# Attention on eight cores: values of two key blocks in every second step, units of maxima one and three in turn

## The chip, the cores and the metric

The kernel runs on the eight cores of one Trainium2 chip. Two cores share one of the four batches; within a batch both compute the whole attention and each keeps its half of the output features. The metric is the device time of the slowest core in microseconds (us). Timings and profiles are of whole executions; a profile is shown for the slowest core, here core 4.

## What is computed

One decoder layer. The change touches only its second part, the cross-attention of 1024 queries over 1024 keys in 16 heads of 32 features, in float32:

```python
def _L0_xattn_ref(q, k, v, mask, W_q, b_q, W_k, b_k, W_v, b_v, W_o, b_o):
    qh, kh, vh = proj(q, W_q, b_q), proj(k, W_k, b_k), proj(v, W_v, b_v)   # (B, 16, 1024, 32)
    scores = jnp.einsum('bhqd,bhkd->bhqk', qh, kh) / jnp.sqrt(jnp.float32(D_K))
    scores = jnp.where(m == 0, jnp.float32(NEG_INF), scores)
    attn = jax.nn.softmax(scores, axis=-1)
    context = jnp.einsum('bhqk,bhkd->bhqd', attn, vh)
    context = context.transpose(0, 2, 1, 3).reshape(B, S, D_MODEL)
    return context @ W_o.T + b_o

x = x + _L0_attn_ref(_layernorm(x), ...)
x = x + _L0_xattn_ref(_layernorm(x), ctx_1024, ctx_1024, mask, ...)
x = x + _L0_ffn_ref(_layernorm(x), ...)
```

## The kernel before

`cross_attention` works in eight groups g: four stacks of four heads, each with two halves of the queries (512 columns). A group has eight key blocks of 128 keys, so the main loop on TensorE runs over n = 0 to 63, with block kb = n mod 8 of group g = n // 8.

Five kinds of work meet there. Each engine's order is written out by hand, and every engine runs its own list in order; semaphores hold an instruction, and all that stands behind it, until what it waits for is done.

- `scores(n, heads)` (L1333): one matmul for each head of a block, keys by 512 queries, into one of only two PSUM banks, `ps_s[h % 2]`. It waits until ScalarE has read that bank two heads earlier (`exp_set`). A step issues the four heads of block n+1 as two pairs, with other work between the pairs.
- ScalarE's exponential (L1271) reads that bank and writes the probabilities into `pt`, which has four slots, one for each of four blocks. It waits for the values of the block four earlier (`pv_mm`) and for the pair sums that read the slot (`pair_set`).
- `values(g, kb)` (L1375): four matmuls with 32 columns each, one per head, accumulated over a group in `ps_ctx`; each is recorded as two, so a block has eight rows (x8). `sums(n)` (L1387): the same shape with ones, on the sum of two blocks that GpSimd has added (`pair_sums`, L1050), so once in two steps.
- `score_rows(g, u)` (L1359): a unit of maxima, two matmuls of queries by 1024 keys into `ps_max[u % 2]`, from which VectorE takes the maximum of each row (L1120, `maximum`). It waits until the maximum of the unit two before is taken (`c_max`): only two units can be in flight. There are 16 units to a group, and they run about a group and a half ahead of the scores. In the loop they come two to a step, for n = 0 to 51; after that there are none left.
- `maxima_transposed(g)` (L1365), at n = 8g - 3 (`turned_at`): turns the maxima of group g. ScalarE (L1240) and VectorE (L1125, `maxima_by_rows`) copy them out, SyncE stores them to HBM and loads them as two rows of the queries, and the first scores of group g wait for that load (`m_rows_in`). The unit u = 2 of the next group waits for L1125 (`mt_evac`).

VectorE's list for a step is: the sums of the last group copied out at step i = 2 (L1131), `maxima_by_rows` where due, the maxima of the step's units, then at i = 3 to 6 one of four parts of a reciprocal (L1137). In the last group all four parts come at i = 2. GpSimd multiplies by the reciprocal (L1057, `normalised`) ahead of the last pair of a group, in the last group ahead of the second.

The list of a step on TensorE, before: scores of two heads; values of block n-1; in odd steps one sum; the transposition where due; scores of the two other heads; two units of maxima. After the loop come the values of the last block and the output projection (L1437).

Of the kernel before, what the change touches and what calls it, by code (L numbers as in the profile page):

```python
# [36 lines left out]
def wait(eng, s, value):  # L37

    if not isinstance(value, int) or value > 0:
        eng.wait_ge(s, value)  # L40
# [727 lines left out]
def cross_attention(nc, x1, mask, ahead, ahead_in, below, bq, bk, bv, q_hi, q_lo, k_hi, k_lo, m_rows, wo, bo, gw1,  # L768
# [3 lines left out]


    _, S, DIM = x1.shape
    DK = 32
    HT = P // DK
    NTILE = DIM // P
    KT = NTILE
    KB = S // P
# [4 lines left out]
    NHALF = 2 * NTILE  # L784
    SCALE = DK ** -0.5
    MASK_ROW, MAX_ROW, ROWS = 3 * DK, 3 * DK + 2, 3 * DK + 4
    UNITS = HT * QB
    PARTS = 4
    STACKS = 2
    PAIRS = KB // 2  # L790
# [15 lines left out]
    LEADS = (2, 2, 2, 1, 1)  # L806
    evacuated = lambda i: 1 + sum(of[0] == PRODUCTS[i][0] for of in PRODUCTS[:i])
    ex = ExitStack()
    with ex:
# [74 lines left out]

        def units_at(n):

            before = lambda n: min(UNITS + sum(LEADS) + 2 * n, UNITS * NHALF)
            return [divmod(u, UNITS) for u in range(before(n), before(n + 1))]

        def turned_at(n):  # L890

            return [g for g in range(1, NHALF) if n == KB * g - 3]
# [6 lines left out]
        def _(sp):  # L899
# [12 lines left out]
            def load_first_keys():  # L912
                for h in range(NG):
                    stored(sp, JOBS.index(("k", 0, h)))
                for i, (_, k) in enumerate(stacked):
                    at = slice(i * DK, (i + 1) * DK)
                    sp.dma_start(ks[0][at, :, :].bitcast(F32), rows(k, 0)).then_inc(first_in, 16)

            def load_first_queries(half, loaded):
                stored(sp, JOBS.index(("q", 0, half)))  # L920
                n = slice(half * QH, (half + 1) * QH)
                for i, (q, _) in enumerate(stacked):
                    at = slice(i * DK, (i + 1) * DK)
                    sp.dma_start(qs[0][at, :, n].bitcast(F32), rows(q, 0)[:, :, n]).then_inc(loaded, 16)
# [155 lines left out]
        def _(dve):  # L1080
# [85 lines left out]
            for n in range(KB * NHALF):  # L1166
                g, i = divmod(n, KB)
                if i == 2 and g:
                    summed(g - 1)
                for of in turned_at(n):  # L1170
                    maxima_by_rows(of)
                for of, u in units_at(n):
                    maximum(of, u)
                if g == NHALF - 1 and i == 2:
                    for part in range(PARTS):
                        inverses(g - 1, part)
                elif 3 <= i < 3 + PARTS and 0 < g < NHALF - 1:
                    inverses(g - 1, i - 3)
# [117 lines left out]
        def _(pe):  # L1296
            def free(i):

                if i >= 0:
                    pe.wait_ge(evac[PRODUCTS[i][0]], evacuated(i))  # L1300
# [24 lines left out]
            def scores(n, heads):  # L1325

                g, kb = divmod(n, KB)
                t, half = divmod(g, 2)
                if kb == 0 and heads[0] == 0:
                    pe.wait_ge(m_rows_in, 16 * g + 16)  # L1330
                for h in heads:
                    wait(pe, exp_set, HT * n + h - 1)
                    pe.matmul(ps_s[h % 2][:, :], ks[t % STACKS][0:ROWS, h, kb * P:(kb + 1) * P],  # L1333
                              qs[t % STACKS][0:ROWS, h, half * QH:(half + 1) * QH], start=True, stop=True
                              ).then_inc(s_mm, 1)

            def score_rows(g, u):

                t, half = divmod(g, 2)
                h, qb = divmod(u, QB)  # L1340
                if u == 0:
                    if g == 0:
                        pe.wait_ge(first_in, 96)
                        pe.wait_ge(rows_set[0], 2)
                        pe.wait_ge(xt_set, NG * TT)
                    elif g == 1:
                        pe.wait_ge(second_in, 48)
                    elif half == 0:
                        pe.wait_ge(stack_in[t % 2], 96 * ((t + 1) // 2))
                        pe.wait_ge(rows_set[1], 2)  # L1350
                    else:
                        pe.wait_ge(half_in[t % 2], 48 * ((t + 1) // 2))
                    pe.wait_ge(mask_rows, HT * min(t + 1, STACKS))
                if u == (0 if g == 1 else 2):
                    wait(pe, mt_evac, min(g, NHALF))
                wait(pe, c_max, UNITS * g + u - 1)
                q = slice(half * QH + qb * P, half * QH + (qb + 1) * P)
                for n in range(2):
                    i = pe.matmul(ps_max[u % 2][:, n, :], qs[t % STACKS][0:MAX_ROW, h, q],  # L1359
                                  ks[t % STACKS][0:MAX_ROW, h, n * 512:(n + 1) * 512], start=True, stop=True)  # L1360
                i.then_inc(c_mm, 1)

            def maxima_transposed(g):
                pe.wait_ge(c_max, UNITS * (g + 1) + (1 if 0 < g < NHALF - 1 else 0))
                pe.transpose(ps_max[0][:, 0, 0:P], neg_max[:, g % 2, :], ident[:, :]).then_inc(mt_mm, 1)  # L1365

            def values(g, kb):
                t = g // 2
                if kb == 0:
                    wait(pe, raw_set, g)  # L1370
                    if g == 0:
                        free(22)
                for h in range(HT):
                    pe.wait_ge(exp_set, HT * (KB * g + kb) + h + 1)
                    last = pe.matmul(ps_ctx[h * DK:(h + 1) * DK, :], vs[:, t, kb, h * DK:(h + 1) * DK],  # L1375
                                     pt[:, kb % 4, h, :], start=kb == 0, stop=kb == KB - 1)
                last.then_inc(pv_mm, 1)

            def sums(n):

                pe.wait_ge(pair_set, n + 1)
                if n % PAIRS == 0:
                    wait(pe, sum_set, n // PAIRS)
                    if n == 0:
                        free(23)
                for h in range(HT):
                    last = pe.matmul(ps_sum[h * DK:(h + 1) * DK, :], ones[:, :], pt_pair[:, n % 2, h, :],  # L1387
                                     start=n % PAIRS == 0, stop=n % PAIRS == PAIRS - 1)
                last.then_inc(sum_mm, 1)
# [8 lines left out]
            u = 0  # L1398
# [15 lines left out]
            for n in range(KB * NHALF):  # L1414
                if n + 1 < KB * NHALF:
                    scores(n + 1, range(HT // 2))
                if n:
                    values(*divmod(n - 1, KB))
                if n % 2 and n > 1:
                    sums((n - 3) // 2)  # L1420
                for g in turned_at(n):
                    maxima_transposed(g)
                if n + 1 < KB * NHALF:
                    scores(n + 1, range(HT // 2, HT))
                for g, u in units_at(n):
                    score_rows(g, u)

            def output(tiles):
                for u in tiles:
                    wait(pe, x2_set, u - 3)  # L1430
                    if u == 0:
                        pe.wait_ge(wo_in, 16)
                        pe.wait_ge(mt_evac, NHALF)
                    for k in range(KT):
                        if k == KT - 1:
                            pe.wait_ge(norm_set, NHALF - 1 + u // TT)
                        i = pe.matmul(mbank[u % 4], att[:, k, u * P:(u + 1) * P], wo_s[:, k, :], start=k == 0,  # L1437
                                      stop=k == KT - 1)
                    i.then_inc(o_mm, 1)
# [18 lines left out]
            def gate_products(g):  # L1458
                pe.wait_ge(gw_set, 1)
                pe.wait_ge(xt_lo_set, (g + 1) * TT)  # L1460
                for t in range(KT):
# [5 lines left out]
                                          start=k == 0 and n == 0, stop=k == KT - 1 and n == 2)  # L1467
                    i.then_inc(gate_mm, 1)

            values(NHALF - 1, KB - 1)  # L1470
            output(range(2))
            sums(PAIRS * NHALF - 1)
# [320 lines left out]
```

## Time and profile before

| | |
|---|---|
| median of three runs | 963.05 us (962.23 to 964.03) |
| the profiled execution, its own time | 963.46 us |
| its span on the slowest core (core 4) | 961.7 us |
| spans of all cores | 948.5 to 961.7 us |
| main loop of the attention, first scores to first output product, core 4 | 485.3 to 721.2 us |
| TensorE busy, whole span | 851.8 us (89%) |
| VectorE, ScalarE, GpSimd busy, whole span | 599.6, 349.2, 363.5 us |

An engine's busy share is an average over stages with different limits. What binds in the loop is read from the order of TensorE's instructions in time, start to start, with the waits noted behind them. In such a row the first number is the start in us from the span's start, the second the time from the first start of the group to its last end; the ends of matmuls are modelled and overlap the next start, so distances are taken between starts. Square brackets give the engine's idle time ahead of the row and what ended it. "PEld" is a weight load, "PE" a matmul.

### The profile page before, as it was taken

Reading aid. Unit: us, or ns where it says so; the run is one execution under the profiler, and the core shown is the slowest. Engines: PE = TensorE matmul, PEld = TensorE weight load, DVE = VectorE, ACT = ScalarE, POOL = GpSimd, SP = SyncE. Lnnn points to the kernel's source line nnn. Section 1 sums busy time; section 2 is a strip of 40 time slices with the busy share of each in tenths; the row PEclk is TensorE's granted clock in tenths of the full one; section 3 lists DMA queues with packets and bytes.
Section 4 is the critical chain, followed back from the end, with each engine's and each line's share of the span. In section 5 each row is a group of like instructions: output and inputs, shape, how many; then the busy total and the mean of one; then the engine's idle time right before and its main releaser. Section 6 shows DMA issues by size and latency. Waiting matters only on the chain. (4 is left out here: it accounts for less than half of the span.)

```text
span 961.7 us, 15744 instructions; the slowest of 8 cores (948.5 to 961.7 us)
## 1 busy us (share of the span) xinstructions
PE 851.8 (89%) x6188; PEld 514.3 (53%) x6188; DVE 599.6 (62%) x961; ACT 349.2 (36%) x626; POOL 363.5 (38%) x210
## 2 busy tenths in 40 slices
PE   3999998778888888788999999999889856999997
PEld 3777887555555543434444444444324644666664
DVE  6433300778888834826646877787415439999992
ACT  2232331343333310300256656666651332433331
POOL 3121110444554411640245579666763011212120
PEclk9999999699999999899989999999999987999999
DMA  7111100910000016370275330600009239999921
GB/s 193 64 44 44 44 1 10 276 47 25 25 25 24 25 34 175 95 188 24 76 188 188 71 65 2 132 2 2 3 18 307 123 106 326 339 345 341 356 104 44
DMA packets 30378, 108.22 MB, mean 113 GB/s; under 512 B 7456, under 2 KB 7840, under 8 KB 28256
## 3 DMA queue, kind: packets, MB, share of 16 engines
q1 hardware_dynamic: 30304, 107.21, 36.4%
q8 instruction: 50, 0.82, 0.4%
q14 instruction: 24, 0.20, 0.1%
HBM read 95.53 MB, written 11.67 MB: 111 GB/s over the span
## 5 line engine op out<-in xcount | busy, mean ns | idle before, releaser
L1120 DVE TENSOR_REDUCE c_neg_max<-c_ps_max 128x1 f32<-128x1024 f32 x128 | 150.1, 1215 | 65.3 <-PE c_ps_max L1359 64.6
L1271 ACT ACTIVATE c_pt<-c_ps_s 128x512 f32<-128x512 f32 x256 | 139.1, 595 | 79.0 <-PE c_ps_s L1333 67.2
L1050 POOL TENSOR_TENSOR c_pt_pair<-c_pt 128x2048 f32<-128x2048 f32 x32 | 146.0, 4572 | 41.9 <-ACT c_pt L1271 41.9
L1538 DVE SCALAR_TENSOR_TENSOR c_f_tw<-c_f_tw,f_g 128x512 f32<-128x512 f32 (+1 forms) x192 | 128.5, 730 | 0.4
L1333 PE MATMUL c_ps_s<-c_qs,c_ks 100*128 100x512 f32 x256 | 95.4, 446 | 8.0 <-ACT c_pt L1271 5.6
L1586 POOL TENSOR_TENSOR c_f_tw<-c_f_tw 128x768 f32<-128x768 f32 x16 | 32.8, 2050 | 144.6 <-ACT c_f_tw L1601 144.6
L1359 PE MATMUL c_ps_max<-c_ks,c_qs 98*128 98x512 f32 x256 | 77.8, 424 | 9.6 <-DVE c_neg_max L1120 4.8
L1333 PEld LDWEIGHTS c_ps_s<-c_qs,c_ks 100*128 100x128 f32 x256 | 44.3, 191 | 77.2 <-ACT c_pt L1271 57.4
L295 PE MATMUL t_bank<-t_xnt_hi,t_w_hi 128*128 128x512 f32 x192 | 76.5, 398 | 3.6 <-DVE kq L241 2.1
L295 PE MATMUL t_bank<-t_xnt_lo,t_w_hi 128*128 128x512 f32 x192 | 76.0, 396 | 0.0
L295 PE MATMUL t_bank<-t_xnt_hi,t_w_lo 128*128 128x512 f32 x192 | 75.9, 395 | 0.0
L1630 PE MATMUL f_bank<-c_f_xnt_hi,f_w_hi 128*128 128x512 f32 x128 | 54.8, 428 | 19.0 <-DVE f_w_lo L1543 19.0
L1375 PE MATMUL c_ps_ctx<-c_pt,c_vs 128*32 128x512 f32 x512 | 69.0, 611 | 0.0
L718 PE MATMUL a_ps_y<-a_wo_s,a_o_s 128*128 128x512 f32 x128 | 65.5, 615 | 0.9 <-DVE a_xs L540 0.9
L1359 PEld LDWEIGHTS c_ps_max<-c_ks,c_qs 98*128 98x128 f32 x256 | 48.8, 195 | 29.7 <-DVE c_neg_max L1120 7.7
L167 POOL TENSOR_TENSOR t_w_lo<-t_stage,t_w_hi 128x1024 fp32r<-128x1024 f32 x12 | 28.7, 2392 | 93.9 <-ACT t_w_hi L250 93.9
L241 DVE SCALAR_TENSOR_TENSOR kq<-kq,t_bank 128x512 f32<-128x512 f32 x32 | 21.6, 686 | 57.8 <-ACT kq L278 57.7
L1640 PE MATMUL f_bank<-f_u,f_w 128*128 128x512 f32 x128 | 57.4, 592 | 0.0
L485 DVE TENSOR_REDUCE a_zmax<-a_za 128x8 f32<-128x512 f32 (+1 forms) x32 | 21.6, 674 | 50.4 <-PE a_za L631 50.2
L1630 PE MATMUL f_bank<-c_f_xnt_lo,f_w_hi 128*128 128x512 f32 x128 | 51.8, 405 | 0.0
L1630 PE MATMUL f_bank<-c_f_xnt_hi,f_w_lo 128*128 128x512 f32 x128 | 51.8, 404 | 0.0
L1020 POOL TENSOR_TENSOR c_wo_s<-c_x_s 128x512 fp32r<-128x512 f32 x16 | 20.4, 1278 | 78.6 <-ACT c_x_s L1225 78.5
(189 smaller groups left out, 1480.5 us busy)
## 6 DMA issues: line engine op xcount, KB each, us to landing
c_f_tw<-in_tw SPq DMA_DIRECT2D x16, 3456.0 KB, 22.9
t_stage<-in_wqkv SPq DMA_DIRECT2D x12, 512.0 KB, 4.1
c_ks<-k_hi SPq DMA_DIRECT2D x8, 512.0 KB, 7.0
c_qs<-q_hi SPq DMA_DIRECT2D x16, 256.0 KB, 11.2
t_xin<-in_x SPq DMA_DIRECT2D x4, 512.0 KB, 8.5
a_xs<-in_x SPq DMA_DIRECT2D x8, 256.0 KB, 2.7
a_wo_s<-in_wo SPq DMA_DIRECT2D x8, 256.0 KB, 6.9
ahead<-in_ctx_t SPq DMA_DIRECT2D x1, 2048.0 KB, 13.7
```

Of the source, the lines that this page charges most:

```text
L295: i = pe.matmul(out, left(a, t), right(b, t), start=t == 0 and n == 0, stop=t == KT - 1 and n == 2)
L718: i = pe.matmul(ps_y[:, :], o_s[:, k % OB, j, :], wo_s[:, j // 2, j % 2, :], start=j == 0, stop=j == NJ - 1)
L1050: pool.tensor_tensor(pt_pair[:, n % 2, :, :], pt[:, (i - 1) % 4, :, :], pt[:, i % 4, :, :], ALU.add).then_inc(pair_set, 1)
L1120: dve.tensor_reduce(neg_max[:, g % 2, u:u + 1], ps_max[u % 2][:, :, :].rearrange("p t n -> p (t n)"), AX.X, ALU.max, negate=True).then_inc ...
L1271: act.activation(pt[:, i % 4, h, :], ps_s[h % 2][:, :], ACT.Exp, scale=SCALE).then_inc(exp_set, 1)
L1333: pe.matmul(ps_s[h % 2][:, :], ks[t % STACKS][0:ROWS, h, kb * P:(kb + 1) * P], qs[t % STACKS][0:ROWS, h, half * QH:(half + 1) * QH], start ...
L1359: i = pe.matmul(ps_max[u % 2][:, n, :], qs[t % STACKS][0:MAX_ROW, h, q], ks[t % STACKS][0:MAX_ROW, h, n * 512:(n + 1) * 512], start=True, ...
L1375: last = pe.matmul(ps_ctx[h * DK:(h + 1) * DK, :], vs[:, t, kb, h * DK:(h + 1) * DK], pt[:, kb % 4, h, :], start=kb == 0, stop=kb == KB - 1)
L1538: dve.scalar_tensor_tensor(out=of[:, 0, :], in0=of[:, e + 1, :], scalar=g_s[:, e:e + 1], in1=of[:, 0, :], op0=ALU.mult, op1=ALU.add).then_ ...
L1586: pool.tensor_tensor(tw_s[f % RING][:, E - 1, :], tw_s[f % RING][:, E - 1, :], tw_s[f % RING][:, E, :], ALU.add).then_inc(pair_set, 1)
L1630: i = pe.matmul(bank[4 + GPB * (f % 2) + h][:, :], (w_hi, w_lo)[wp][:, f % SPLIT, t * P:(t + 1) * P], (xnt_hi, xnt_lo)[xp][:, t, h * GT:(h ...
L1640: i = pe.matmul(bank[k * GPB + h][:, :], w2[:, f % SPLIT, k * P:(k + 1) * P], u[:, f % 2, h * GT:(h + 1) * GT], start=f == 0, stop=f == FT ...
```

## The change

On TensorE the values of blocks n-2 and n-1 are issued together in every even step, with one sum behind them; an odd step has no values and no sum. The sum of a pair of blocks comes one step later than before. The units of maxima, two in each step before, are one in an even step and three in an odd one; in an odd step the first of the three stands between the two pairs of scores, where the values stood. VectorE's list follows the same `units_at`. Where a transposition is due (always in an odd step), it now stands behind that first unit, while on VectorE `maxima_by_rows` stays ahead of the unit's maximum. After the loop the values of block 62 and a sum are added ahead of those of block 63. No instruction is added or taken away in all.

```diff
         def units_at(n):
-            before = lambda n: min(UNITS + sum(LEADS) + 2 * n, UNITS * NHALF)
+            before = lambda n: min(UNITS + sum(LEADS) + 2 * n - n % 2, UNITS * NHALF)
             return [divmod(u, UNITS) for u in range(before(n), before(n + 1))]
...
             for n in range(KB * NHALF):
                 if n + 1 < KB * NHALF:
                     scores(n + 1, range(HT // 2))
-                if n:
+                units = units_at(n)
+                if n % 2 == 0 and n:
+                    values(*divmod(n - 2, KB))
                     values(*divmod(n - 1, KB))
-                if n % 2 and n > 1:
-                    sums((n - 3) // 2)
+                    if n > 2:
+                        sums((n - 4) // 2)
+                elif units:
+                    score_rows(*units.pop(0))
                 for g in turned_at(n):
                     maxima_transposed(g)
                 if n + 1 < KB * NHALF:
                     scores(n + 1, range(HT // 2, HT))
-                for g, u in units_at(n):
+                for g, u in units:
                     score_rows(g, u)
...
+            values(NHALF - 1, KB - 2)
+            sums(PAIRS * NHALF - 2)
             values(NHALF - 1, KB - 1)
             output(range(2))
             sums(PAIRS * NHALF - 1)
```

## Rows read from the trace of the kernel before

**Rows 1.** Busy time by stretch: us, PE, PEld, DVE, ACT, POOL, PEclk, DMA, GB/s.
```profile
686.00:721.00 35.00, 30.08 (x167) 9.27 (x166) 6.03 (x8) 21.38 (x40) 24.37 (x8) 1.00 0.07 14
```
**Rows 2.** Timeline of TensorE, a period of two steps in the third group.
```profile
554.99 0.73 PE L1333 MATMUL c_ps_s<-c_qs,c_ks 100*128 100x512 f32 x2
555.56 1.09 PE L1359 MATMUL c_ps_max<-c_ks,c_qs 98*128 98x512 f32 x4
556.49 0.68 PE L1333 MATMUL c_ps_s<-c_qs,c_ks 100*128 100x512 f32 x2
557.09 1.06 PE L1375 MATMUL c_ps_ctx<-c_pt,c_vs 128*32 128x512 f32 x8
558.09 0.73 PE L1333 MATMUL c_ps_s<-c_qs,c_ks 100*128 100x512 f32 x2
...
560.20 1.07 PE L1375 MATMUL c_ps_ctx<-c_pt,c_vs 128*32 128x512 f32 x8
561.08 1.04 PE L1387 MATMUL c_ps_sum<-c_pt_pair,c_ones 128*32 128x512 f32 x8
562.05 0.73 PE L1333 MATMUL c_ps_s<-c_qs,c_ks 100*128 100x512 f32 x2
```
**Rows 3.** Timeline of all engines: two units and the maxima taken from them.
```profile
526.37 1.09 PE L1359 MATMUL c_ps_max<-c_ks,c_qs 98*128 98x512 f32 x4
...
527.04 2.35 DVE L1120 TENSOR_REDUCE c_neg_max<-c_ps_max 128x1 f32<-128x1024 f32 x2 [1.71 <-PE c_ps_max L1359]
```
**Rows 4.** Timeline of all engines, where no units are left.
```profile
681.86 0.74 PE L1333 MATMUL c_ps_s<-c_qs,c_ks 100*128 100x512 f32 x2
...
682.40 2.27 ACT L1271 ACTIVATE c_pt<-c_ps_s 128x512 f32<-128x512 f32 x4 [0.65 <-PE c_ps_s L1333]
...
683.05 0.99 PE L1333 MATMUL c_ps_s<-c_qs,c_ks 100*128 100x512 f32 x2 [0.45 <-ACT c_pt L1271]
683.54 0.19 PEld L1333 LDWEIGHTS c_ps_s<-c_qs,c_ks 100*128 100x128 f32 x1 [0.30 <-ACT c_pt L1271]
...
683.97 1.06 PE L1375 MATMUL c_ps_ctx<-c_pt,c_vs 128*32 128x512 f32 x8
```
**Rows 5.** Groups of instructions in the loop (485 to 722 us), costs of one.
```profile
L1050 POOL TENSOR_TENSOR c_pt_pair<-c_pt 128x2048 f32<-128x2048 f32 x32 | 146.0, 4572 | 41.9 <-ACT c_pt L1271 41.9
...
L1120 DVE TENSOR_REDUCE c_neg_max<-c_ps_max 128x1 f32<-128x1024 f32 x105 | 123.2, 1214 | 52.8 <-PE c_ps_max L1359 52.1
...
L1137 DVE RECIPROCAL c_inverse<-c_sum_s 128x128 f32<-128x128 f32 x28 | 25.7, 934 | 0.0
...
L1057 POOL TENSOR_TENSOR c_att<-c_raw,c_inverse 128x512 f32<-128x512 f32 x7 | 9.0, 1290 | 30.5 <-DVE c_inverse L1137 30.5
...
L1131 DVE COPY c_sum_s<-c_ps_sum 128x512 f32<-128x512 f32 x7 | 4.8, 682 | 12.3 <-PE c_ps_sum L1387 12.3
```
**Rows 6.** Timeline of all engines at a transposition of maxima.
```profile
539.92 0.33 PE L1365 MATMUL c_ps_max<-c_ident,c_neg_max 128*128 128x128 f32 x1
...
540.28 0.27 ACT L1240 ACTIVATE c_max_t<-c_ps_max 16x128 fp32r<-16x128 f32 x1 [1.33 <-PE c_ps_max L1365]
...
540.58 0.28 DVE L1125 TENSOR_TENSOR c_max_t<-c_ps_max,c_max_t 16x128 fp32r<-16x128 f32 x1 [0.18 <-ACT c_max_t L1240]
...
540.91 1.19 PE L1359 MATMUL c_ps_max<-c_ks,c_qs 98*128 98x512 f32 x4 [0.20 <-DVE c_max_t L1125]
...
541.95 0.62 PE L1333 MATMUL c_ps_s<-c_qs,c_ks 100*128 100x512 f32 x2
```
**Rows 7.** Timeline of TensorE: start and end of the stretches compared.
```profile
498.66 0.72 PE L1333 MATMUL c_ps_s<-c_qs,c_ks 100*128 100x512 f32 x2
...
690.92 0.72 PE L1333 MATMUL c_ps_s<-c_qs,c_ks 100*128 100x512 f32 x2 [1.20 <-DMA c_qs<-m_rows]
...
717.80 0.73 PE L1333 MATMUL c_ps_s<-c_qs,c_ks 100*128 100x512 f32 x2
...
721.18 4.13 PE L1437 MATMUL c_ps_max<-c_wo_s,c_att 128*128 128x512 f32 x9
```

## The prediction

> **What bounds the kernel now.** The loop of the attention runs from 498.66 us (the first point at which both orders have done the same work) to the first output product at 721.18 us [rows 7]. I read TensorE's order in time first, because it is the list that the change rewrites. A period of two steps takes 562.05 - 554.99 = 7.06 us [rows 2]. Start to start: scores of two heads to what follows 0.57; two units of maxima 0.93, so 0.46 each; scores, held a little, to values 0.60; values to scores 1.00; values to the sum 0.88; sum to scores 0.97. No gap stands in these rows, so TensorE looks like the bound. The stretch without units says otherwise: it has 8 matmuls fewer in a period, and still the second pair of scores comes 1.19 us after the first [rows 4], of which 0.45 is idle time ended by ScalarE's exponential. That is the turn of a bank: scores at 681.86, exponentials from 682.40, the next scores into the same bank at 683.05. Its second head follows at 683.54 (0.49 later), the next work at 683.97 (0.92 after the first). So the loop has two bounds close together: TensorE's own issue, and the turn of the two score banks, 1.19 us from one pair of scores to the next. Today each pair is followed by 0.93 to 1.85 us of other work, which covers nearly all of the turn.
>
> **The change, part by part.** No instruction is added, and no DMA is issued from another list. What moves is the cover. I follow one new period from the scores behind the sum, at time 0:
>
> Pair a at 0 is free, its first unit of maxima at 0.57 ends at 1.03. Pair b must wait for the turn: 1.19 and 1.68, where today's order would have values there to fill it; 0.16 is lost. The popped unit goes out at 1.19 + 0.92 = 2.11 and lasts to 2.57. Pair c: its turn allows 2.38, TensorE is there at 2.57; its second head waits for its own turn, 1.68 + 1.19 = 2.87, and the next work follows 0.43 later (683.54 to 683.97 [rows 4]), at 3.30. Then come two units, the first at 3.30, the second at 3.76, if nothing holds it.
>
> Something does. A unit waits for the maximum of the unit two before. The maximum starts 0.67 after its unit (526.37 to 527.04 [rows 3]) and takes 1.21 [rows 5]. The popped unit of 2.11 therefore has its maximum from 2.78 to 3.99, and the last unit, which needs that bank, starts at 4.04 (0.05 from the end of VectorE's work to the matmul: 540.58 + 0.28 to 540.91 [rows 6]), not at 3.76. After such a hold the following scores come 1.04 after a start that covers two units (540.91 to 541.95), against 0.93 free, so a held unit costs 1.04 - 0.46 = 0.58. Pair d: 4.62. Behind it stand values, values, sum: 5.19, 6.07, 6.95, and the next pair a at 7.92. I take values to values as 0.88, like values to the sum, the same shape; the other end is 1.00, as to scores. The exponentials of c and d are hidden behind these 2.73 us. So a plain period is 7.92 against 7.06, 0.86 more.
>
> Two things lengthen single periods. At i = 4 and i = 6 a part of the reciprocal, 0.93, stands on VectorE between the maximum of the first unit (1.24 to 2.45) and that of the popped one, which then runs 3.39 to 4.60; the last unit starts at 4.65, and the period is 8.53. Where a transposition is due it goes out behind the popped unit, at 2.57; ScalarE copies from 2.93, VectorE's copy L1125 from 3.23 [rows 6], or from 3.39 behind a reciprocal, and only after its 0.28 comes the popped unit's maximum: to 4.72, or 4.88. The last unit starts at 4.77 or 4.93, the period is 8.65 or 8.81. What queues behind the held unit on TensorE is pair d, and with it ScalarE.
>
> From n = 2 to 51 there are 25 periods: 14 plain, 5 with a reciprocal part alone (groups 1 to 5), 5 with both, 1 with a transposition alone (n = 5). 14 x 7.92 + 5 x 8.53 + 5 x 8.81 + 8.65 = 206.2 us. Today the same work, from 498.66 to 683.05, takes 184.4: more than 25 x 7.06 = 176.5, as it holds six transpositions, waits for the rows of maxima and for pair sums. Difference +21.8.
>
> Then the stretch without units. Its period becomes 3 turns and a tail: 3 x 1.19 + 0.92 + 0.88 + 0.88 + 0.97 = 7.22. From 683.05 on there are five of them, 36.1; the transposition at n = 53 delays one chain of exponentials by ScalarE's 0.27; then 717.80 to 721.18, 3.38, is the same work in both [rows 7]. In the last group the reciprocal is taken in one go: sums copied out 0.68, four parts 3.7, the product 1.29, a pair sum 4.57 [rows 5], all in a line from the sum's end, 10.3 with some 0.1 of starting up. The exponential of block 62 needs that slot and would start at 7.22 + 1.19 + 0.54 = 8.95: about 1.4 lost. Together 41.2 against 721.18 - 683.05 = 38.1: +3.1.
>
> What is gained is in these sums already. The first scores of a group wait 1.20 for their rows at 690.92 [rows 7]; there the transposition went out at 683.97 + 0.88 + 0.97 = 685.8 [rows 2, 4], and the rows took 5.1. In the new order it stands a period and 1.19 ahead of them, less the 2.1 to 2.6 at which it goes out itself: 7.22 + 1.19 - 2.11 = 6.3 at least, so that wait ends. The sum that comes a step later finds its pair ready. SyncE's rows and stacks start from the same events, with more time to their use. After the loop everything is only shifted: TensorE hands on to the output projection in line.
>
> Two more bounds. A hold of pair d's second head, or a popped unit that pays the 0.12 of a held one too, would add up to 0.2 a period, 31 x 0.2 = 6. In the other direction, if the last unit is not held, see the second rival.
>
> One rule of the Trainium skill favours the change: TensorEngine Tiling (Array Packing), Key Properties, says that changing the tiling mode drains TensorE. The trace agrees: values to scores 1.00, values to the sum of the same tiling 0.88 [rows 2]; one such change less in a period is 31 x 0.12 = 3.7 us, and by that rule alone the kernel would be at 959.8.
>
> **The rivals.**
> Faster, by packing: if the score banks turned fast enough, only issue would count: 4 x 0.57 + 4 x 0.46 + 0.88 + 0.88 + 0.97 = 6.85, 25 periods 171.3 instead of 184.4, so about 950 us. The point that decides is whether 0.57 + 0.46 = 1.03 of work between two pairs covers the turn. For it: the drop of one change of shape, the waits for rows. Against: the turn of 1.19 in the stretch without units. Chance 0.06.
> The last unit isn't held, and the turn alone costs: pair d at 4.22, period 7.52; with the copies at a transposition (L1125 holds the third unit, some 0.5, six times) 25 periods give 191, +6.6, and +3.1 behind: 973. It would need a maximum that ends 0.3 us sooner than [rows 3, 5] say. Chance 0.10.
> No change to speak of (within 0.2%, about what a measurement can tell from none): the turn and what is gained cancel. Chance 0.04.
> More is held than I see, GpSimd's pair sums as a new bound (4.57 and 1.29 in a period) or a lower clock: over 997. TensorE, busy 30.08 of 35 us without units, has its full clock there [rows 1]; the new order leaves it no less busy. Chance 0.08.
> That the lists don't do what they say is not a case: both are plain loops, and their counts agree.
>
> **How the numbers follow.** +21.8 + 3.1 = +24.9 on the profiled execution's 963.46 gives 988.4; it is 0.4 above the median of the runs, so 988.0 for the median. Chance of this case 0.72. The range goes from 970, which takes in the second rival, to 997 with the 0.2 a period: about 0.8. Faster 0.06, within 0.2% 0.04, slower 0.72 + 0.10 + 0.08 = 0.90.
>
> **What would show it.** In the profile of the changed kernel: 1.19 from the scores behind a sum to the next, with an idle time ended by ScalarE, in every period; the last of the three units held by VectorE's maximum, starting 1.9 after the popped unit; periods of 7.9, 8.5 and 8.8 us in that order within a group; 7.2 in the stretch without units; no wait for the rows of maxima. The forecast fails if the popped unit or its maximum starts earlier than I have it, or if values behind values take far less than 0.88.

## The result and the profile after

The changed kernel takes 988.19 us (987.41 to 998.91) against 963.54 us of the kernel before in the same comparison; the ratio is 1.0268, with a 95% interval of 1.0218 to 1.0318. It is slower by 24.7 us; 988.0 had been forecast. The sum is met; two of its terms are not, and they make up for each other in part (below).

The execution that was profiled is the longest of the four, 998.91 us, and its slowest core, core 4, was granted 0.79 to 0.81 of TensorE's clock for 60 us of the loop. So the loop is read on core 7, which from 487.30 us to the end of the loop has the full clock in all but two short stretches. The experiments ran on three other chips, where the kernel before takes 988 to 992 us and its slowest cores are mostly granted some 0.91 of the clock; each is compared with the kernel before on its own chip, and its periods are read in stretches with the clock at 1.00. In some executions the cores of one die run slower than those of the other at a lower granted clock, and the comparisons of times below use the other executions, of which some kernels have only one or two.

The same period of two steps as in [rows 2], now in the changed kernel, with VectorE's maxima (timeline of all engines, core 7; start, duration, engine, line; the line numbers are those before plus one):

```profile
576.26 0.73 PE L1334 MATMUL c_ps_s<-c_qs,c_ks 100*128 100x512 f32 x2
...
577.45 0.99 PE L1334 MATMUL c_ps_s<-c_qs,c_ks 100*128 100x512 f32 x2
577.50 1.22 DVE L1121 TENSOR_REDUCE c_neg_max<-c_ps_max 128x1 f32<-128x1024 f32 x1 [2.89 <-PE c_ps_max L1360]
...
578.28 0.63 PE L1360 MATMUL c_ps_max<-c_ks,c_qs 98*128 98x512 f32 x2
...
578.95 3.53 DVE L1121 TENSOR_REDUCE c_neg_max<-c_ps_max 128x1 f32<-128x1024 f32 x3 [0.22 <-PE c_ps_max L1360]
...
580.23 0.30 PEld L1360 LDWEIGHTS c_ps_max<-c_ks,c_qs 98*128 98x128 f32 x2 [0.57 <-DVE c_neg_max L1121]
...
581.37 1.92 PE L1376 MATMUL c_ps_ctx<-c_pt,c_vs 128*32 128x512 f32 x16
...
583.11 1.04 PE L1388 MATMUL c_ps_sum<-c_pt_pair,c_ones 128*32 128x512 f32 x8
...
584.09 0.73 PE L1334 MATMUL c_ps_s<-c_qs,c_ks 100*128 100x512 f32 x2
```

A period takes 584.09 - 576.26 = 7.83 us; forecast 7.92, before 7.06. The second pair of scores comes 1.19 after the first although only one unit, 0.57 + 0.46, stands between them: the turn of the banks, as in [rows 4]. The unit popped out between the scores starts at 578.28, its maximum at 578.95 (0.67 later, as in [rows 3]), and the weights of the last unit wait 0.57 for the end of that maximum and start at 580.23, 1.95 after the popped unit (forecast 1.93). Two blocks of values take 583.11 - 581.37 = 1.74, 0.87 each, so values behind values cost no more than values ahead of a sum [rows 2].

Periods with a part of the reciprocal, and with a transposition besides (timeline of TensorE, core 7):

```profile
567.96 0.73 PE L1334 MATMUL c_ps_s<-c_qs,c_ks 100*128 100x512 f32 x2
...
572.42 0.73 PE L1360 MATMUL c_ps_max<-c_ks,c_qs 98*128 98x512 f32 x2 [0.58 <-DVE c_neg_max L1121]
...
591.90 0.73 PE L1334 MATMUL c_ps_s<-c_qs,c_ks 100*128 100x512 f32 x2
...
594.42 0.33 PE L1366 MATMUL c_ps_max<-c_ident,c_neg_max 128*128 128x128 f32 x1
...
596.54 0.73 PE L1360 MATMUL c_ps_max<-c_ks,c_qs 98*128 98x512 f32 x2 [0.40 <-DVE c_neg_max L1121]
...
600.39 0.73 PE L1334 MATMUL c_ps_s<-c_qs,c_ks 100*128 100x512 f32 x2
```

From 567.96 to 576.26 it is 8.30 (forecast 8.53), from 591.90 to 600.39 8.49 (forecast 8.81). In both the scores stand behind a last unit that VectorE holds; the transposition is the matmul at 594.42.

The stretch without units, and the two ends of the whole comparison (timeline of TensorE, core 7):

```profile
487.30 0.73 PE L1334 MATMUL c_ps_s<-c_qs,c_ks 100*128 100x512 f32 x2
...
689.12 0.73 PE L1334 MATMUL c_ps_s<-c_qs,c_ks 100*128 100x512 f32 x2
...
705.20 0.73 PE L1334 MATMUL c_ps_s<-c_qs,c_ks 100*128 100x512 f32 x2
706.38 0.99 PE L1334 MATMUL c_ps_s<-c_qs,c_ks 100*128 100x512 f32 x2 [0.45 <-ACT c_pt L1272]
...
712.39 0.73 PE L1334 MATMUL c_ps_s<-c_qs,c_ks 100*128 100x512 f32 x2
...
716.87 3.24 PE L1376 MATMUL c_ps_ctx<-c_pt,c_vs 128*32 128x512 f32 x16
719.86 1.49 PE L1388 MATMUL c_ps_sum<-c_pt_pair,c_ones 128*32 128x512 f32 x8
721.28 0.73 PE L1334 MATMUL c_ps_s<-c_qs,c_ks 100*128 100x512 f32 x2
...
731.84 4.56 PE L1442 MATMUL c_ps_max<-c_wo_s,c_att 128*128 128x512 f32 x10
```

Four pairs of scores stand in a row, 1.18 to 1.19 apart, each but the first behind an idle time that the exponential ends (0.45, 0.19 and 0.20). The period from 705.20 to 712.39 takes 7.19 us (forecast 7.22, before 7.06). The next takes 8.89: two blocks of values take 2.99 instead of 1.74, the sum 1.42 instead of 0.97. That is the clock. Busy time by stretch, core 7, in the columns of [rows 1], the last three being PEclk, DMA share and GB/s:

```profile
705.20:712.40 7.20, 6.35 (x37) 2.10 (x33) 0.00 (x0) 4.36 (x8) 4.56 (x1) 1.00 0.00 0
712.40:721.30 8.90, 8.06 (x37) 2.43 (x33) 4.08 (x5) 4.36 (x8) 4.52 (x2) 0.81 0.00 0
```

For a part of that stretch TensorE ran at 1.2 instead of 2.4 GHz. The same shows at 693.67, where two blocks of values take 3.31. In all the 25 periods, from 487.30 to 689.12, take 201.8 us (forecast 206.2; before, from 498.66 to 681.86, 183.2), and from 689.12 to the output projection at 731.84 it is 42.7 (forecast 41.2; before, from 681.86 to 721.18, 39.3 [rows 4, 7]): 18.6 + 3.4 = 22.0 us on this core. In both kernels the point between the two stretches is the second pair of scores of step 52, with 200 matmuls of scores behind the starting point. The prediction took the pair after it in the kernel before, at 683.05, and so had 184.4 and 38.1: its +21.8 and +3.1 are +23.0 and +1.9, with the same sum. On cores 2 and 3 of the same execution the loop, from its first to its last scores, takes 256.7 and 258.1 us, where core 7 takes 254.3 and the kernel before has 232.1, 229.9 and 232.2 on these three; their granted clock is lower in the stretch without units and, on core 3, at the start of the loop. That the rest of the 24.7 goes with the lower clock on such cores is argued and not shown: the executions of some 988 us left no trace.

Core 2 shows one more wait, in the last period of the stretch (timeline of all engines):

```profile
732.37 2.27 ACT L1272 ACTIVATE c_pt<-c_ps_s 128x512 f32<-128x512 f32 x4 [1.47 <-POOL c_pt_pair L1051]
```

This is the exponential of block 62 behind GpSimd's pair sum, forecast as 1.4. Of the eight cores it shows on this one alone, the only one on which the period before took 7.19 us; on the seven others the clock fell in that period, which took 8.9 to 10.1, and gave GpSimd the time. In the second trace of this kernel, taken beside the experiments on the stretch without units, it is the same: 1.47 to 1.49 on the five cores with 7.19 us before it, none on the three with 8.9.

### The profile page after: what moved, and what is told of

It is laid out like the page before. It is cut to its first block and busy times, and to the rows that moved or that the text cites. A ratio compares the mean times of both kernels' runs of the same rounds, so it can differ in the third digit from the quotient of the medians.

```text
span 997.1 us, 15744 instructions; the slowest of 8 cores (972.7 to 997.1 us)
## 1 busy us (share of the span) xinstructions
PE 889.5 (89%) x6188; PEld 523.0 (52%) x6188; DVE 598.8 (60%) x961; ACT 350.6 (35%) x626; POOL 366.9 (37%) x210
## 5 line engine op out<-in xcount | busy, mean ns | idle before, releaser
L1334 PE MATMUL c_ps_s<-c_qs,c_ks 100*128 100x512 f32 x256 | 107.6, 472 | 6.0 <-ACT c_pt L1272 5.6
L1360 PE MATMUL c_ps_max<-c_ks,c_qs 98*128 98x512 f32 x256 | 94.1, 457 | 13.8 <-DVE c_neg_max L1121 9.2
L1593 POOL TENSOR_TENSOR c_f_tw<-c_f_tw 128x768 f32<-128x768 f32 x16 | 35.9, 2244 | 142.1 <-ACT c_f_tw L1608 142.1
L1334 PEld LDWEIGHTS c_ps_s<-c_qs,c_ks 100*128 100x128 f32 x256 | 48.3, 198 | 75.7 <-ACT c_pt L1272 40.2
```

The lines of the kernel that those rows point to most:

```text
L1593: pool.tensor_tensor(tw_s[f % RING][:, E - 1, :], tw_s[f % RING][:, E - 1, :], tw_s[f % RING][:, E, :], ALU.add).then_inc(pair_set, 1)
```

## The experiments

The theory: each pair of scores needs 1.19 us of other work behind it, as only two banks turn between TensorE and ScalarE; the values taken out of the odd steps leave two gaps that a single unit (0.46) doesn't fill, and three units close together run into the two banks of the maxima. The rivals: only one of the two counts; or the values in a row cost something themselves.

**One half of the change at a time.** The values together, the units as before:

```diff
-            before = lambda n: min(UNITS + sum(LEADS) + 2 * n - n % 2, UNITS * NHALF)
+            before = lambda n: min(UNITS + sum(LEADS) + 2 * n, UNITS * NHALF)
...
-                elif units:
-                    score_rows(*units.pop(0))
```

> The changed kernel with the units of maxima two and two again, both behind the second pair of scores; the values stay together with the sum in every second step. My theory (the turn of the two score banks is left uncovered where the values are gone): in the odd step two pairs of scores stand with nothing between them, 1.19 us apart where 0.57 would do; a plain period is 7.60 us (0.57 + 0.92 + 1.19 + 0.72 + 0.92 + 0.57 + 0.87 + 0.87 + 0.97), longer at a transposition, about 985 us in all. Rival (the values together cost nothing, the three units in a row do it all): a period near 7.06 us, 963 us or a little less.

It took 1021.85 and 1029.23 us against 988.67 and 991.54 of the kernel before, 3.6% more. Timeline of TensorE, core 3:

```profile
592.71 0.73 PE L1334 MATMUL c_ps_s<-c_qs,c_ks 100*128 100x512 f32 x2
...
594.20 0.68 PE L1334 MATMUL c_ps_s<-c_qs,c_ks 100*128 100x512 f32 x2
595.28 0.99 PE L1334 MATMUL c_ps_s<-c_qs,c_ks 100*128 100x512 f32 x2 [0.40 <-ACT c_pt L1272]
...
600.29 0.73 PE L1334 MATMUL c_ps_s<-c_qs,c_ks 100*128 100x512 f32 x2
```

A wait for GpSimd, in the timeline of all engines of the same core:

```profile
619.72 1.79 ACT L1272 ACTIVATE c_pt<-c_ps_s 128x512 f32<-128x512 f32 x3 [1.31 <-POOL c_pt_pair L1051]
620.37 1.25 PE L1334 MATMUL c_ps_s<-c_qs,c_ks 100*128 100x512 f32 x2 [1.41 <-ACT c_pt L1272]
```

The stretch around it, columns as in [rows 1]:

```profile
617.00:626.00 9.00, 7.59 (x28) 4.11 (x31) 4.71 (x4) 4.46 (x8) 7.10 (x2) 0.72 0.97 203
```

A plain period is 600.29 - 592.71 = 7.58 us, as my theory had it (7.60), and the idle time behind the bare pair of scores is ScalarE's. But the kernel is 3.6% slower, not the 2.2% of 985 us: at 619.72 the exponential waits 1.31 for GpSimd's pair sum, TensorE stands 1.41 behind it, and over the 9 us around it the granted clock is 0.72. The 25 periods take 214 to 231 us on the eight cores, at a mean granted clock of 0.86 to 0.93, where 25 x 7.60 would be 190. The theory of the plain period holds; the waits for GpSimd and the lower clock were not in it.

The units one and three, the values as before:

```diff
-            before = lambda n: min(UNITS + sum(LEADS) + 2 * n, UNITS * NHALF)
+            before = lambda n: min(UNITS + sum(LEADS) + 2 * n - n % 2, UNITS * NHALF)
```

> The kernel before with the units of maxima one and three in turn and nothing else. My theory: the third of three units in a row must wait for VectorE's maximum of the first, so it starts 0.67 + 1.21 + 0.05 = 1.93 us after the first and not 0.92 after, about 1.0 lost, and the held unit costs 0.12 more; with it the single unit no longer covers the turn of the banks (0.16). A period of about 8.2 to 8.4 us, less about 7 us of waits for the rows of maxima that end: 985 to 996 us. Rival (the order of the values is what costs, units may stand anywhere): 963 us.

It took 1023.01 to 1025.11 us against 988.67 and 991.54, 3.5% more (996 would have been 3.4%). Timeline of TensorE, core 4:

```profile
568.87 0.73 PE L1333 MATMUL c_ps_s<-c_qs,c_ks 100*128 100x512 f32 x2
569.44 1.09 PE L1359 MATMUL c_ps_max<-c_ks,c_qs 98*128 98x512 f32 x4
571.39 0.73 PE L1359 MATMUL c_ps_max<-c_ks,c_qs 98*128 98x512 f32 x2 [0.86 <-DVE c_neg_max L1120]
...
577.48 0.72 PE L1333 MATMUL c_ps_s<-c_qs,c_ks 100*128 100x512 f32 x2
```

The third unit starts 1.95 after the first, 0.86 of it idle behind VectorE's maximum, and a period is 8.61 us, somewhat over the 8.2 to 8.4. So each half of the change costs by itself, each by its own mechanism, and both rivals that blame one half alone fall. Each half alone also costs more than both together (3.6% and 3.5% against 2.7%): in the changed kernel the popped unit stands in the gap that the values left, and splits the three units.

**Each wait shortened.** Half of the maximum, in the changed kernel:

```diff
-                dve.tensor_reduce(neg_max[:, g % 2, u:u + 1], ps_max[u % 2][:, :, :].rearrange("p t n -> p (t n)"),
+                dve.tensor_reduce(neg_max[:, g % 2, u:u + 1], ps_max[u % 2][:, 0, :],
```

> The changed kernel with each maximum taken over 512 of the 1024 keys, which leaves out half of the work of VectorE's maxima and changes the maxima. My theory: the last of the three units is held by the maximum of the unit popped out between the scores; with some 0.7 us instead of 1.21 this hold ends, plain periods fall from 7.82 to 7.40 us and the ones with a part of the reciprocal from 8.30 to about the same 7.4, those at a transposition to about 7.9: 25 periods take 14 us less, 974 us. Rival (only the score banks bind): 988 us, no change.

997.25 and 998.27 us against 988.67 and 991.54, 0.8% more where the whole change costs 2.7% (974 would have been 1.1%). Timeline of TensorE, core 5:

```profile
572.72 0.73 PE L1334 MATMUL c_ps_s<-c_qs,c_ks 100*128 100x512 f32 x2
...
575.92 1.09 PE L1360 MATMUL c_ps_max<-c_ks,c_qs 98*128 98x512 f32 x4
576.85 0.63 PE L1334 MATMUL c_ps_s<-c_qs,c_ks 100*128 100x512 f32 x2
...
580.12 0.73 PE L1334 MATMUL c_ps_s<-c_qs,c_ks 100*128 100x512 f32 x2
```

The hold is gone (0.93 from the two units to the scores, as before the change) and the period is 7.40 us, to the hundredth as forecast. The hold was 0.42 in a plain period and more in those with a reciprocal, which fall from 8.30 to 7.45. The 25 periods take 188.2 us on this core, 13.6 less than on core 7 of the changed kernel; 14 had been forecast.

Half of the exponential, in the changed kernel:

```diff
-                        act.activation(pt[:, i % 4, h, :], ps_s[h % 2][:, :], ACT.Exp, scale=SCALE).then_inc(exp_set, 1)
+                        width = 512 if n < 4 else 256
+                        act.activation(pt[:, i % 4, h, 0:width], ps_s[h % 2][:, 0:width], ACT.Exp, scale=SCALE).then_inc(exp_set, 1)
```

> The changed kernel with ScalarE's exponential over 256 of the 512 columns from the fifth block on, which leaves out half of that work. My theory: the turn of the score banks falls from 1.19 to about 0.95 us and the pairs of scores with one unit between them are 1.03 apart; but then the popped unit goes out at 1.60 while VectorE is still at the maximum of the unit before (to 2.45), so the last unit is held until 3.71 and a plain period is 7.57 us: the hold by VectorE takes over most of what the turn gives back. With 0.7 a period less where no units are left, some 978 us. Rival (the turn alone costs): the period falls to about 6.9 us, 955 to 960 us.

1007.48 to 1007.60 us against 988.67 and 991.54, 1.8% more. Timeline of TensorE, core 6:

```profile
599.91 0.73 PE L1335 MATMUL c_ps_s<-c_qs,c_ks 100*128 100x512 f32 x2
...
600.96 0.70 PE L1335 MATMUL c_ps_s<-c_qs,c_ks 100*128 100x512 f32 x2
...
603.57 0.74 PE L1361 MATMUL c_ps_max<-c_ks,c_qs 98*128 98x512 f32 x2 [0.40 <-DVE c_neg_max L1121]
...
607.41 0.73 PE L1335 MATMUL c_ps_s<-c_qs,c_ks 100*128 100x512 f32 x2
```

Now the second pair of scores follows after 1.05, as fast as the unit between them lets it, but the hold behind VectorE takes over: the period is 7.50 us (forecast 7.57) and not 6.9. The two waits lie in a row behind each other, and shortening one lengthens the other.

Both of these edits together:

> The changed kernel with both leavings-out at once: exponentials over 256 of 512 columns from the fifth block on, maxima over 512 of 1024 keys. My theory: the turn of the banks and the hold by VectorE's maximum are the whole price; with both shortened TensorE only issues, and a plain period is 4 x 0.57 + 4 x 0.46 + 0.87 + 0.87 + 0.97, 6.8 us, below the 7.06 of the kernel before; with a part of the reciprocal or a transposition about 7.4. Some 1% less than the kernel before. Rival (the values in a row cost something of their own, in TensorE or in the slots of the probabilities): plain periods stay at 7.3 us or more, and the kernel stays above the kernel before.

969.96 us against 974.65 of the kernel before, one execution of each: 0.5% less, but too few to tell, so the totals are left open. Timeline of TensorE, core 2:

```profile
566.41 0.73 PE L1335 MATMUL c_ps_s<-c_qs,c_ks 100*128 100x512 f32 x2
...
573.26 0.73 PE L1335 MATMUL c_ps_s<-c_qs,c_ks 100*128 100x512 f32 x2
```

A plain period is 6.85 us: the sum of the issue times, the time of my faster rival. So the values in a row cost nothing of their own, and the two waits are the price of the change in the loop. The 25 periods take 177.4 us on this core, against 183.2 of the kernel before and 180.4 of the control below; no run halves the maxima in the kernel before as well. Of the 0.21 between 7.06 and 6.85 the control gives 0.10 to the shorter exponential. The other 0.11 agrees with one change from values to scores less in a period, 1.00 against 0.88 [rows 2]. The Trainium skill (TensorEngine Tiling (Array Packing), Key Properties) says that a change of tiling mode drains TensorE. The 0.11 us agree with that.

The control, the same half of the exponential in the kernel before:

> The kernel before with exponentials over 256 of 512 columns from the fifth block on: the control to the two runs with half of the exponential. My theory: with two units behind each second pair of scores the turn of the banks is covered, so half an exponential gives back almost nothing while there are units (7.06 to about 6.95 us a period, 0.1 x 25), and some 0.5 us a period where there are none: 0.3 to 0.6% less than the kernel before. Rival (ScalarE's exponentials bind in the kernel before as well): the periods fall by 0.25 us or more, 1% less.

973.31 us against 974.65, one execution of each. Timeline of TensorE, core 4:

```profile
541.48 0.73 PE L1334 MATMUL c_ps_s<-c_qs,c_ks 100*128 100x512 f32 x2
...
548.44 0.72 PE L1334 MATMUL c_ps_s<-c_qs,c_ks 100*128 100x512 f32 x2
...
677.35 0.93 PE L1334 MATMUL c_ps_s<-c_qs,c_ks 100*128 100x512 f32 x2 [2.95 <-DMA c_qs<-m_rows]
```

A period is 6.96 instead of 7.06, as forecast, so the exponentials hardly bind the kernel before while there are units. The total doesn't show the 0.3 to 0.6%: the loop's first to last scores take 228.2 us on this core against 232.8 on core 4 of the trace of the kernel before, but at 677.35 the wait for the rows of maxima has grown to 2.95, behind which the granted clock is 0.59 for 4 us, and the times of this kernel spread from 970.58 to 1002.07. For the total the run is inconclusive.

**The stretch without units.** The changed kernel with the old order from n = 53 on:

```diff
+            LAST = 52
...
-                if n % 2 == 0 and n:
+                if n > LAST:
+                    values(*divmod(n - 1, KB))
+                    if n % 2:
+                        sums((n - 3) // 2)
+                elif n % 2 == 0 and n:
...
-            values(NHALF - 1, KB - 2)
-            sums(PAIRS * NHALF - 2)
```

> The changed kernel, but from n = 53 on, where there are no units of maxima left, in the order of the kernel before (values in each step). It isolates the stretch without units, which took 42.7 us on core 7 of the changed kernel and 38.1 before, part of it with TensorE at half its clock behind four pairs of scores in a row. My theory: that stretch returns to about 38 us with the clock full, and the kernel is 4 to 5 us faster than the changed one, still 2% slower than the kernel before. Rival (the clock falls for other reasons, or the stretch is paid for elsewhere): no difference to the changed kernel.

Beside it the changed kernel itself:

> The changed kernel again, on the same chip as the runs beside it, to compare them at equal state: plain periods of 7.8 us at full clock, 2.7% slower than the kernel before.

With the old order at the end one execution took 991.24 us, against 1014.31 (median of four) of the changed kernel and 974.65 (one) of the kernel before: too few for a price, which the traces give. Timeline of TensorE, core 0 of the kernel with the old order at the end:

```profile
688.69 0.73 PE L1334 MATMUL c_ps_s<-c_qs,c_ks 100*128 100x512 f32 x2
...
727.70 7.13 PE L1447 MATMUL c_ps_max<-c_wo_s,c_att 128*128 128x512 f32 x16
```

Busy time by stretch, columns as in [rows 1]: this stretch, and the same on core 1 of the changed kernel beside it:

```profile
688.70:727.70 39.00, 33.96 (x192) 10.53 (x188) 6.11 (x9) 23.53 (x44) 27.00 (x8) 1.00 0.05 13
688.05:731.83 43.78, 38.14 (x191) 12.23 (x188) 6.12 (x9) 23.55 (x44) 26.88 (x8) 0.92 0.05 13
```

With the old order the stretch takes 39.0 to 39.2 us on the eight cores, at a granted clock of 1.00 on each; in the changed kernel beside it 42.7 to 45.2, at 0.85 to 0.92. The 25 periods ahead of it are the same in both, 201.6 to 205.2 us. So the order of this stretch is what lets the clock fall there, and the stretch is worth 3.5 to 6.2 us a core. It returns to what it takes in the kernel before, 39.3 us (the 38.1 of the expectation starts a pair of scores too late).

**Use of it.** The kernel before, with the sum in one of the two bare gaps of that stretch:

```diff
-                if n % 2 and n > 1:
+                if n % 2 and 1 < n < 52:
                     sums((n - 3) // 2)
...
                     scores(n + 1, range(HT // 2, HT))
+                if n % 2 and n >= 52:
+                    sums((n - 3) // 2)
```

> The kernel before, but from n = 53 on, where there are no units, the sum stands behind the second pair of scores and not behind the values. It uses the other half of the theory: in that stretch four pairs of scores, two values and a sum took 7.06 us a period because two of the four gaps between scores were empty and cost 1.19 us each. With the sum in one of them a period is 0.57 + 0.97 + 0.57 + 1.00 + 1.19 + 0.92 + 1.00 = 6.2 us; five periods give 4 us back, less a longer wait for the rows of maxima and for GpSimd at the end: some 3 us, 0.3% faster than the kernel before. Rival (that stretch is bound by TensorE or GpSimd): no change.

987.66 us against 991.63, a ratio of 0.997 with an interval of 0.9948 to 0.9991. Timeline of TensorE, core 3:

```profile
712.75 0.99 PE L1333 MATMUL c_ps_s<-c_qs,c_ks 100*128 100x512 f32 x2 [0.45 <-ACT c_pt L1271]
...
719.17 0.99 PE L1333 MATMUL c_ps_s<-c_qs,c_ks 100*128 100x512 f32 x2 [0.45 <-ACT c_pt L1271]
```

A period is 6.42 us instead of 7.06 (forecast 6.2), and the stretch takes 35.7 to 35.9 us on the eight cores where core 4 of the kernel before takes 39.3. Slightly faster than the kernel before: the interval lies wholly below 1. With the transposition a step earlier as well:

```diff
-            return [g for g in range(1, NHALF) if n == KB * g - 3]
+            return [g for g in range(1, NHALF) if n == KB * g - 4]
...
-                if u == (0 if g == 1 else 2):
+                if u == 0:
...
-                pe.wait_ge(c_max, UNITS * (g + 1) + (1 if 0 < g < NHALF - 1 else 0))
+                pe.wait_ge(c_max, UNITS * (g + 1))
```

> The same with the transposition of the maxima one step earlier (n = 8g - 4, when the last unit of the group has just gone out), so that the rows of maxima are in time for the first scores of a group. My theory: this ends the waits of 0.3 to 1.2 us for these rows, seven times: 2 to 4 us more, 0.5 to 0.7% faster than the kernel before. Rival (the wait only moves to the unit behind the transposition, which needs the same PSUM bank): the same time as with the sum apart alone.

991.37 us against 991.63, a ratio of 1.0006 (0.9989 to 1.0024). Timeline of TensorE, core 3:

```profile
571.39 0.33 PE L1365 MATMUL c_ps_max<-c_ident,c_neg_max 128*128 128x128 f32 x1 [0.48 <-DVE c_neg_max L1120]
...
572.59 1.17 PE L1359 MATMUL c_ps_max<-c_ks,c_qs 98*128 98x512 f32 x4 [0.40 <-DVE c_max_t L1125]
```

The rival was right in kind: no row shows a wait for the rows of maxima any more, but the transposition now waits 0.48 for VectorE's maximum of the last unit, and the units behind it 0.40 instead of 0.20 [rows 6]. It comes dearer than the rival had it, which was the time of the sum apart alone: the 25 periods take 190.1 to 190.9 us instead of 185.8 to 188.3 there, and the gain of the sum apart is gone.

## Why the prediction was right, and where it was wrong

- The turn of the score banks, 1.19 us, read in the stretch without units and carried into the loop: right. It stands behind the sum in every period after (1.18 or 1.19 on core 7, and 1.28 at the first scores of a group), and the halved exponential takes it away.
- The hold of the last unit by the maximum of the popped one: right in kind and size (1.95 from start to start, 1.93 forecast; 0.42 a period by the halved maximum).
- The sum of the 25 periods, 206.2: too high by 4.4. The popped unit goes out 0.83 and not 0.92 after the pair of scores that waited (577.45 to 578.28), which makes the plain period 7.83; I had taken 0.92 from values. Those with a reciprocal or a transposition are 8.30 and 8.49 instead of 8.53 and 8.81: there VectorE's list sets the time, and the sum put its instructions end to end, while on core 7 each starts 0.07 to 0.09 before the one ahead of it ends (a maximum from 569.20 to 570.43, the reciprocal behind it from 570.34, the next maximum from 571.20), two and three times in such a period.
- The stretch without units, 41.2: too low by 1.5. The step that failed is "TensorE, busy 30.08 of 35 us without units, has its full clock there [rows 1]; the new order leaves it no less busy". The rows of the busy time do stay (6.35 of 7.20 us, 88%), but the clock fell to 1.2 GHz twice in this stretch all the same and cost 1.57 us at 693.67 and 1.70 in the period from 712.39. The 1.4 us for GpSimd's pair sum were right in kind and size: core 2 shows 1.47. On core 7 they are hidden, as the second fall held the scores back by longer than that. Five periods at full clock (four of 7.19, one of 7.26), the 1.47 and the last 3.37 are 40.9, so without the clock the term would have been met.
- So 988.0 came out by +23.0 and +1.9 (recorded as +21.8 and +3.1, with the point between them a pair of scores too late) where core 7 has +18.6 and +3.4, and the slower clock of other cores probably goes with the rest. The mechanisms are shown; that the number met to 0.2 us is luck, errors of both signs.
- The wait for the rows of maxima ends: right on core 7, where no row of the timeline shows one; cores 3 and 6 still have 0.9 and 1.6 us of it in all.

## What to carry to other kernels

Where two banks turn between two engines, read the length of one turn from a stretch without cover, and ask of every new order how much other work stands between two users of a bank: putting like work together saves its changes of shape (0.1 us here) and uncovers turns of 1.2 us. Count the other double buffers on the way too: three units in a row in two banks cost most of a reduction (the third starts 1.95 us after the first, not 0.92). And what is free in a full stretch is not free behind it: here the last twelve steps had gaps to fill, and moving one sum into them was the only gain found. When two halves of a change are tried alone, their costs need not add: here each half was dearer than the whole.

## What had not been expected of the hardware

TensorE's granted clock went to 1.2 GHz in stretches in which its rows show it busy 88% of the time and no gap is over 0.55 us: behind four pairs of scores a turn apart (0.45, 0.19 and 0.20 idle), values and sums then take 2.99 and 1.42 us instead of 1.74 and 0.97. In the stretch without units it did so on all eight cores of the changed kernel, on both chips that have a trace of it (mean granted clock 0.79 to 0.96), and on no core of the kernel before nor of the one with the old order at its end, where values stand between the pairs. Yet three of the five periods on core 7 kept the full clock with the same order of instructions. What exactly decides it within this order is open; no run here was made to tell it.
